# Reordering GpSimd's program in a fused attention and mixture-of-experts block

## The chip, the cores and the metric

One core of a Trainium2 chip runs the whole block. The metric is the device time of one execution in microseconds. Engines: PE (TensorE, PEld its weight loads), DVE (VectorE), ACT (ScalarE), POOL (GpSimd), SP (the queue that issues most transfers).

## The reference

Sixteen sequences of 512 tokens with 256 channels go through one transformer block. `mod` comes from a small product of `silu(c)` and gives six rows per sequence.

```python
h = _layernorm(x) * (1 + ca) + sa
x = x + ga * attention(h)          # 16 heads of 16, rope, softmax, projection
h = _layernorm(x) * (1 + cb) + sb
x = x + gb * ffn(h)                # 16 experts, 4 per token, weighted, plus a shared one
```

The router of the ffn scores 16 experts per token (sigmoid, four groups, best two groups, best four experts) and weights their outputs. The reference applies every expert to every token and combines with zeros for those not picked; the kernel computes only the four picked ones.

## The kernel before

The program runs 19 iterations `b` of 16 slots `e`, each engine's order written out by hand in its own `iteration(b)`. Iteration `b` holds the attention of sequence `b`, the preparation of `b + 1` (q, k, v, rope, splitting into bf16 parts) and the LayerNorm 1 of `b + 2`, the second LayerNorm and the router of `b - 1`, and in each slot one step of the experts.

- **Slots 0 to 5, maxima.** PE computes score tiles in pairs (L1097). Part of them VectorE reduces from PSUM (L1362); four pairs a slot ScalarE copies to SBUF as bf16 (L819), where VectorE folds them with maxima (`fold`, L1377) and reduces. `split_maxima` turns the result into rows for q.
- **Slots 6 and 7, q, k, v of the next sequence.** PE projects, VectorE applies rope, ScalarE copies a bf16 part (`part_copies`, L855), GpSimd subtracts it (`remainders`, L618), twice for each half; SP writes the parts to memory and loads the stacks q and k in slots 11 and 14.
- **Slots 8 to 13, exponentials.** PE computes scores (L1121), ScalarE exponentials (L832), PE multiplies with v (L1133), VectorE normalises by quads (`norm`). Slots 14 and 15 hold the projection and the residual, slot 0 the statistics of the second LayerNorm.

**Second LayerNorm.** VectorE takes the variance in slot 0 (`ln_stats`, L1434), GpSimd its power -0.5 (`rstd`, L622), VectorE writes the normalised rows in slot 1 ahead of its maxima (`second_rows`, L1440), PE turns them in slots 2 and 3, and GpSimd multiplies and adds the modulation in two instructions (`modulate`, L629 and L632), which wait for that turn. The first quad's `norm` in slot 9 waits for `modulate`, because it overwrites `both`, where the modulation's rows lie. **First LayerNorm** of `b + 2`: statistics in slot `LN1_STATS` on VectorE, the power on GpSimd at the head of the same slot in its own order (it waits there until VectorE has reached the end of that slot), rows in slot 11.

**Experts.** Two sequences make a pair `p`. In slot 11 of an even iteration VectorE knows the place of each token and expert (`slots`, L1614). GpSimd then scatters the modulated rows to memory by 32 indirect transfers of 128 rows (`scatter`, L647). SP loads 256 tokens for each of 24 steps (`first_tokens` for the first two, `load_tokens`), PE turns them (`turn_tokens`, L997) one slot ahead of gate and up products, ScalarE takes a tanh, VectorE multiplies (`gated`, L1313), PE turns and multiplies down, ScalarE stores. The first step of a pair is in slot 3 of an odd iteration from 3 on, so its tokens are turned in slot 2. `first_tokens` waits for all 32 transfers. Shared-expert steps lie in slots 4 to 7, routed ones in all others.

**Results.** GpSimd gathers a pair's results in 16 groups `g`: `gather(g)` issues two indirect transfers (L668), `weigh(g - 1)` multiplies and adds (L681, L683, L685); each fourth group ends a quarter with a multiplication by the gate (L689) and an accumulating store (L693). `gathers(p, [..])` does `gather(g)` and `weigh(g - 1)` for each entry. Groups 0 to 10 lie in odd iterations from 5, groups 11 to 15 in even ones from 6. Iteration 16 has its own places.

GpSimd runs all of this in order: power, remainders, gathers, scatter. Semaphores carry the waits between engines.

Of the kernel before, what the change touches and what calls it, by code (L numbers as in the profile page):

```python
# [17 lines left out]
NB, N, C = 16, 512, 256  # L18
# [47 lines left out]
ROWS_SLOT = (5, 9)  # L66
QKV_SLOT, V_SLOT = 6, 7
EXP_GROUPS = {8: 3, 9: 3, 10: 3, 11: 3, 12: 2, 13: 2}
LN1_STATS, LN1_ROWS, LN1_TURN, LN1_SPLIT = 10, 11, (12, 13), 14
TAIL, PROJ = 14, 15  # L70
STACK_SLOT = (11, 14)

# [1 line left out]
NPAIR = NB // 2  # L74
# [4 lines left out]
FIRST_STEP = (3, 3)  # L79
HIN, YST = 2, 2  # L80
GATHERS = PT * TOPK
# [14 lines left out]
def second_norm(b):  # L96

    return (1, 2, 3) if b < NB else (0, 1, 2)
# [50 lines left out]
def routed_next(b, e):  # L149

    step = step_at(b, e + 1) if e + 1 < POS else step_at(b + 1, 0)
    return step[1] if step and step[0] == "routed" else None
# [30 lines left out]
def build(nc, x, cT, wmod, wqkv, qkb, vb, pw, pb, gk, gb, wffn, cosT, sinT, ident_in, tri_in, order_in, counts_in,  # L183
          out):
    ctx = ExitStack()
    with ctx:  # L186
# [259 lines left out]
        def _(sp):  # L446
# [74 lines left out]
            def first_tokens(p):  # L521

                scattered(sp, p)
                for r in range(PAIR_STEPS * p, PAIR_STEPS * p + HIN):
                    if r >= HIN:
                        sp.wait_ge(s_tt, r - HIN + 1)
                    s = r - PAIR_STEPS * p
                    src = hs[p % 2].rearrange("(s t p) c -> s p t c", p=P, t=2)[s]
                    sp.dma_start(hin[r % HIN][:, :, :], src).then_inc(s_hin[r % HIN], 16)
# [11 lines left out]
            def iteration(b):  # L541
                attends, more = b < NB, b + 1 < NB
                for e in range(POS):
                    turned = routed_next(b, e)
                    if turned is not None:
                        load_tokens(turned + HIN)
                    if e == 0:
                        if b == 0:
                            load_x_res(0)
                            load_weights(range(0, WEIGHT_DMAS // 2))  # L550
                        elif b <= NB:
                            load_gate_half(b - 1)
                        if b == 1:
                            write_zeros()
                    if b % 2 and b >= FIRST_STEP[0] and b // 2 - 1 < NPAIR and e == FIRST_STEP[1] - 2:
                        first_tokens(b // 2 - 1)
                    if e == 2:
                        if b + 2 < NB:
                            load_x_ln(b + 2)
                        if b % 2 and b >= 5:  # L560
                            load_gates((b - 5) // 2)
                    if attends and e == ROWS_SLOT[0] + 1:
                        shift_rows(b, 0)
                        if b == 0:
                            load_weights(range(WEIGHT_DMAS // 2, WEIGHT_DMAS))
                    if more and e == V_SLOT:
                        write_parts(b + 1, 0)
                    if attends and e == ROWS_SLOT[1]:
                        shift_rows(b, 1)
                    if e == base_slots(b)[1] and 0 < b <= NB:  # L570
                        store(b - 1)
                        if attends:
                            load_x_res(b)
                    if more and e == V_SLOT + 2:
                        write_parts(b + 1, 1)
                    if more and e in STACK_SLOT:
                        stack(b + 1, STACK_SLOT.index(e))
                    if attends and e == TAIL:
                        load_rows(b)
# [31 lines left out]
        def _(pool):  # L611
            def remainders(n, t, which, members=range(2)):

                for r in members:
                    k = PART_STEPS * n + 4 * t + 2 * which + r
                    pool.wait_ge(s_pa, k + 1)
                    dst = rope_a[t][r] if which == 0 else parts[:, 2, r, :]
                    pool.tensor_tensor(dst, rope_a[t][r], parts[:, which, r, :], ALU.subtract).then_inc(s_pp, 1)  # L618
# [16 lines left out]
            def scatter(p, units):  # L635

                if 0 in units:
                    pool.wait_ge(s_rp, ROUTE_OPS * p + SLOTS_KNOWN)
                    pool.wait_ge(s_md, 4 * p + 4)
                    if p:  # L640
                        scattered(pool, p - 1)
                    pool.wait_ge(s_zero, 16 * ZERO_DMAS)
                    if p >= 2:
                        pool.wait_ge(s_tt, PAIR_STEPS * (p - 1))
                for j in units:
                    at = bass.IndirectOffsetOnAxis(ap=idx[:, p % 3, j:j + 1], axis=0)
                    pool.indirect_dma_start(hs[p % 2], at, rows[:, j // TOPK, :], None).then_inc(s_sc[j // (GATHERS // 2)], 16)  # L647
# [73 lines left out]
            def iteration(b):  # L721
                attends, more = b < NB, b + 1 < NB
                scatters, gathered = {}, {}
                if b % 2 == 0 and 2 <= b <= NB:
                    scatters = {12: range(0, 8), 13: range(8, 16), 14: range(16, 24), 15: range(24, GATHERS)}
                    if b == NB:
                        scatters = {8: range(GATHERS)}
                if b % 2 and b >= 5:
                    gathered = {8: [0], 9: [1], 10: [2, 3], 11: [4, 5], 12: [6, 7], 13: [8], 14: [9], 15: [10]}
                if b % 2 == 0 and b >= 6:  # L730
                    gathered = {8: [11], 9: [12, 13], 10: [14], 11: [15, 16]}
                    if b == NB:
                        gathered = {0: [11], 1: [12], 2: [13], 5: [14, 15, 16]}
                for e in range(POS):
                    if 1 <= b <= NB and e == 0:
                        rstd(b - 1, s_ln2, ve2, rstd2, s_rstd2)
                    if e == LN1_STATS and b + 2 < NB:
                        rstd(b + 2, s_ln1, ve1, rstd1, s_rstd1)
                    if e == 2 and b == 0:
                        rstd(1, s_ln1, ve1, rstd1, s_rstd1)  # L740
                    if 1 <= b <= NB and e == second_norm(b)[2] + 1:
                        modulate(b - 1)
                    if e in scatters:
                        scatter(b // 2 - 1, scatters[e])
                    if e in gathered:
                        gathers((b - 5) // 2, gathered[e])
                    if more and e == QKV_SLOT:
                        remainders(b + 1, 0, 0)
                        remainders(b + 1, 0, 1)
                    if more and e == V_SLOT + 1:  # L750
                        remainders(b + 1, 1, 0)
                        remainders(b + 1, 1, 1)
# [1118 lines left out]
```

## Time and profile before

| what | value |
|---|---|
| median of 3 runs | 2508.53 us (2508.17 to 2512.26) |
| the profiled execution's own time | 2505.6 us |
| its span, first to last instruction | 2503.6 us |
| PE busy | 2025.3 us (81%) |
| DVE busy | 1573.0 us (63%) |
| ACT busy | 1356.6 us (54%) |
| POOL busy | 1094.8 us (44%), 964 instructions |
| granted TensorE clock, mean | 0.912 |

The durations below come from the profiled execution, whose own time lies 2 us outside its span. A busy share is a mean over slots with different limits, so it tells little about one slot. In the rows a group gives the count, the busy time in us, the mean of one in ns, and the idle time of its engine just before, with the instruction that ended most of it. A timeline row gives the start and the length in us, the engine, line and operation, what it writes and reads, how many instructions are merged, and in brackets the idle time before with its releaser. Issues of indirect transfers show on POOL as work; the transfers themselves land later.

### The profile page before, as it was taken

The page shows a single profiled execution, that of the slowest core. Times are in us where ns is not written, and L with a number is a line of the kernel's source. Part 1 is how long each engine was busy: PE and PEld are TensorE (multiplying, and loading weights), DVE is VectorE, ACT ScalarE, POOL GpSimd, SP SyncE. Part 2 cuts the span into 40 slices and gives each one's busy share as a digit, 9 for nine tenths or more (in the row PEclk, how much of TensorE's full clock was granted, in tenths as well). Part 3 has the DMA queues.
Part 4 walks back from the last instruction along what each step waited for, and adds up shares of the span by engine and source line. Part 5 has one row for each costly group of instructions (what it writes and reads, how often), then busy time and mean ns, then how long its engine had stood idle before and what let it go on. Part 6 is the DMA issues. An engine that isn't in the chain of part 4 may idle for free. (4 is left out here: it accounts for less than half of the span.)

```text
span 2503.6 us, 34287 instructions
## 1 busy us (share of the span) xinstructions
PE 2025.3 (81%) x10112; PEld 1137.6 (45%) x10112; DVE 1573.0 (63%) x3213; ACT 1356.6 (54%) x2419; POOL 1094.8 (44%) x964
## 2 busy tenths in 40 slices
PE   4678886999899796979869796987969799797990
PEld 3124242555555443545544454544435455455660
DVE  5547575757685774748665584847747485746552
ACT  1365664666566474646647564664746466561110
POOL 1012025202535365263725455352653637637675
PEclk8598897999999898989989898998989899898995
DMA  2756425252627164262716445271643627234663
GB/s 97 182 98 219 84 60 129 73 133 73 187 84 167 48 155 146 90 154 89 188 60 155 109 123 160 94 159 43 159 143 93 149 78 201 83 112 129 195 178 92
DMA packets 229405, 311.23 MB, mean 124 GB/s; under 512 B 28512, under 2 KB 205024, under 8 KB 222320
## 3 DMA queue, kind: packets, MB, share of 16 engines
q1 hardware_dynamic: 143728, 183.18, 28.2%
q0 software_dynamic: 33280, 75.53, 12.1%
q10 hardware_dynamic: 52224, 50.34, 6.2%
q8 instruction: 93, 1.52, 0.3%
q14 instruction: 80, 0.66, 0.1%
HBM read 169.95 MB, written 138.48 MB: 123 GB/s over the span
## 5 line engine op out<-in xcount | busy, mean ns | idle before, releaser
L832 ACT ACTIVATE pt<-S 128x512 f32<-128x512 f32 x1024 | 549.0, 602 | 71.1 <-PE S L1121 62.3
L1097 PE MATMUL S<-ks,qs 96*128 96x512 bf16 x1024 | 327.9, 428 | 287.9 <-DVE mx L1362 223.1
L819 ACT ACTIVATE pt<-S 128x1024 bf16<-128x1024 f32 x384 | 386.5, 1027 | 288.1 <-PE S L1097 277.3
L974 PE MATMUL GU<-w_s,hT 128*128 x1376 | 356.5, 405 | 11.7 <-ACT hT L786 7.9
L1121 PE MATMUL S<-qs,ks 98*128 98x512 bf16 x1024 | 321.9, 384 | 37.3 <-ACT pt L832 22.2
L1377 DVE TENSOR_TENSOR pt<-pt 128x2048 bf16<-128x2048 bf16 (+3 forms) x384 | 327.2, 852 | 9.3
L974 PEld LDWEIGHTS GU<-w_s,hT 128*128 128x128 f32 x1376 | 275.2, 205 | 65.2 <-issue 25.6
L1097 PEld LDWEIGHTS S<-ks,qs 96*128 96x128 bf16 x1024 | 87.7, 103 | 450.1 <-DVE mx L1362 254.3
L647 POOL DMA_INDIRECT hs<-rows,idx x256 | 251.3, 982 | 92.0 <-issue 76.8
L1133 PE MATMUL S<-pt,v_s 128*32 128x512 f32 x2048 | 274.5, 606 | 0.0
L1030 PE MATMUL Y<-w_s,inT 128*128 (+1 forms) x1024 | 264.6, 386 | 8.7 <-ACT inT L793 6.5
L1313 DVE SCALAR_TENSOR_TENSOR ff<-ff,GU 128x256 f32<-128x256 f32 x234 | 98.0, 419 | 252.5 <-ACT ff L779 251.6
L668 POOL DMA_INDIRECT gat<-ys,idx x224 | 223.3, 997 | 75.6 <-issue 59.1
L1121 PEld LDWEIGHTS S<-qs,ks 98*128 98x128 bf16 x1024 | 92.5, 97 | 349.8 <-ACT pt L832 286.3
L779 ACT ACTIVATE ff<-GU 128x256 f32<-128x256 f32 x234 | 90.4, 386 | 284.0 <-PE GU L974 284.0
L1030 PEld LDWEIGHTS Y<-w_s,inT 128*128 128x128 f32 x1024 | 179.8, 191 | 47.5 <-issue 28.7
L618 POOL TENSOR_TENSOR pt<-pt,parts 128x512 f32<-128x512 f32 x32 | 42.0, 1314 | 355.4 <-ACT parts L855 355.4
L1362 DVE TENSOR_REDUCE mx<-S 128x2 f32<-128x1024 f32 x128 | 156.1, 1219 | 58.4 <-PE S L1097 58.3
L622 POOL TENSOR_TENSOR rstd<-ve,mhalf 128x4 f32<-128x4 f32 x32 | 33.2, 1037 | 337.0 <-DVE ve L1434 336.9
L629 POOL TENSOR_TENSOR rows<-rows,both 128x1024 f32<-128x1024 f32 x16 | 46.4, 2900 | 254.8 <-PE T L1140 254.8
L974 PE MATMUL GU<-w_s,hf 128*128 128x256 f32 x496 | 125.7, 399 | 5.7 <-ACT hf L837 5.7
L1440 DVE TENSOR_SCALAR rows<-xa,mv,rstd 128x256 f32<-128x256 f32 x64 | 22.2, 411 | 170.2 <-POOL rstd L622 170.2
(190 smaller groups left out, 3261.4 us busy)
## 6 DMA issues: line engine op xcount, KB each, us to landing
hin<-hs SPq DMA_DIRECT2D x192, 256.0 KB, 2.9
ys<-yst ACTq DMA_DIRECT2D x192, 256.0 KB, 2.8
part_rows<-parts SPq DMA_DIRECT2D x64, 384.0 KB, 2.7
qs<-part_rows SPq DMA_DIRECT2D x192, 128.0 KB, 5.2
ks<-part_rows SPq DMA_DIRECT2D x192, 128.0 KB, 7.7
hs<-yst SPq DMA_DIRECT2D x8, 1536.0 KB, 13.5
xl<-x SPq DMA_DIRECT2D x16, 512.0 KB, 4.3
xa<-x SPq DMA_DIRECT2D x16, 512.0 KB, 3.8
```

The costliest lines, as they stand in the source:

```text
L647: pool.indirect_dma_start(hs[p % 2], at, rows[:, j // TOPK, :], None).then_inc(s_sc[j // (GATHERS // 2)], 16)
L668: pool.indirect_dma_start(gat[:, g % 2, t, :], None, ys[p % 2], at).then_inc(s_gt[g % 2], 16)
L819: act.activation(tiles_b[e % 2][:, 2 * j:2 * j + 2, :], S4[:, lo:lo + 2, :], ACT.Copy).then_inc(s_ra, 1)
L832: act.activation(pt[:, g % 2, j, :], S[s % 3], ACT.Exp, scale=SM_SCALE).then_inc(s_ex, 1)
L974: mm = pe.matmul(gate_ups[gate_up_bank(n)][:, t * C:(t + 1) * C], tokens[t][c], w_s[:, bass.ds(weights_at[n][t] + c * C, C)], start=(c == ...
L1030: mm = pe.matmul(Y[:, t * C:(t + 1) * C], inT[m % 2][:, t * P:(t + 1) * P], w_s[:, bass.ds(weights_at[m][t] + 2 * C, C)], start=(m == term ...
L1097: mm = pe.matmul(banks[j], qs[0:ROWS, h, q * P:(q + 1) * P], ks[0:ROWS, h, :], start=True, stop=True)
L1121: pe.matmul(S[s % 3], ks[0:ROWS + SHIFT_ROWS, h, kt * P:(kt + 1) * P], qs[0:ROWS + SHIFT_ROWS, h, :], start=True, stop=True).then_inc(s_st, 1)
L1133: mm = pe.matmul(O[32 * j:32 * j + 32, :], v_s[:, b % 2, kt, h * VW:h * VW + 32], pt[:, g % 2, j, :], start=(kt == 0), stop=(kt == TT - 1))
L1313: dve.scalar_tensor_tensor(ff[n % 2][:, :, :], ff[n % 2][:, :, :], 1.0, gu[gate_up_bank(n)][:, :, 0, :], ALU.add, ALU.mult).then_inc(s_fd, 1)
L1362: dve.tensor_reduce(mx[:, 2 * k:2 * k + 2], S4[:, lo:lo + 2, :], AX.X, ALU.max, negate=True).then_inc(s_rd, 1)
L1377: dve.tensor_tensor(tiles[:, :, 0:n], tiles[:, :, 0:n], tiles[:, :, n:2 * n], ALU.max).then_inc(s_fo, 1)
```

## The change

Five things move; no instruction is added or taken away.

- `LN1_STATS` goes from 10 to 8: VectorE's statistics of LayerNorm 1 are made in slot 8, and GpSimd's power stands at the head of slot 9.
- The scatter of a pair starts a slot earlier: eight transfers each in slots 11, 12 and 13 of the even iteration. The last eight move from slot 15 to slot 0 of the odd iteration behind it, behind LN2's power there.
- `modulate` moves from slot 4 to slot 7, behind the first half's remainders (slot 6) and in front of the second half's (slot 8). Iteration 16 keeps its place.
- Gathers: groups 9 and 10 a slot earlier (13 and 14) in odd iterations; in even ones group 11 goes to slot 6, 12 to slot 8, 13 and 14 to slot 9, 15 and the last weights to slot 10.
- SP's `first_tokens` is written at the head of slot 2 and no longer at the end of slot 1.

```diff
--- before.py
+++ after.py
@@ -66,7 +66,7 @@
 ROWS_SLOT = (5, 9)
 QKV_SLOT, V_SLOT = 6, 7
 EXP_GROUPS = {8: 3, 9: 3, 10: 3, 11: 3, 12: 2, 13: 2}
-LN1_STATS, LN1_ROWS, LN1_TURN, LN1_SPLIT = 10, 11, (12, 13), 14
+LN1_STATS, LN1_ROWS, LN1_TURN, LN1_SPLIT = 8, 11, (12, 13), 14
 TAIL, PROJ = 14, 15
 STACK_SLOT = (11, 14)
 
@@ -541,6 +541,8 @@
             def iteration(b):
                 attends, more = b < NB, b + 1 < NB
                 for e in range(POS):
+                    if b % 2 and b >= FIRST_STEP[0] and b // 2 - 1 < NPAIR and e == FIRST_STEP[1] - 1:
+                        first_tokens(b // 2 - 1)
                     turned = routed_next(b, e)
                     if turned is not None:
                         load_tokens(turned + HIN)
@@ -552,8 +554,6 @@
                             load_gate_half(b - 1)
                         if b == 1:
                             write_zeros()
-                    if b % 2 and b >= FIRST_STEP[0] and b // 2 - 1 < NPAIR and e == FIRST_STEP[1] - 2:
-                        first_tokens(b // 2 - 1)
                     if e == 2:
                         if b + 2 < NB:
                             load_x_ln(b + 2)
@@ -722,31 +722,35 @@
                 attends, more = b < NB, b + 1 < NB
                 scatters, gathered = {}, {}
                 if b % 2 == 0 and 2 <= b <= NB:
-                    scatters = {12: range(0, 8), 13: range(8, 16), 14: range(16, 24), 15: range(24, GATHERS)}
+                    scatters = {11: range(0, 8), 12: range(8, 16), 13: range(16, 24)}
                     if b == NB:
                         scatters = {8: range(GATHERS)}
+                if b % 2 and 3 <= b < NB:
+                    scatters = {0: range(24, GATHERS)}
                 if b % 2 and b >= 5:
-                    gathered = {8: [0], 9: [1], 10: [2, 3], 11: [4, 5], 12: [6, 7], 13: [8], 14: [9], 15: [10]}
+                    gathered = {8: [0], 9: [1], 10: [2, 3], 11: [4, 5], 12: [6, 7], 13: [8, 9], 14: [10]}
                 if b % 2 == 0 and b >= 6:
-                    gathered = {8: [11], 9: [12, 13], 10: [14], 11: [15, 16]}
+                    gathered = {6: [11], 8: [12], 9: [13, 14], 10: [15, 16]}
                     if b == NB:
                         gathered = {0: [11], 1: [12], 2: [13], 5: [14, 15, 16]}
                 for e in range(POS):
                     if 1 <= b <= NB and e == 0:
                         rstd(b - 1, s_ln2, ve2, rstd2, s_rstd2)
-                    if e == LN1_STATS and b + 2 < NB:
+                    if e == LN1_STATS + 1 and b + 2 < NB:
                         rstd(b + 2, s_ln1, ve1, rstd1, s_rstd1)
                     if e == 2 and b == 0:
                         rstd(1, s_ln1, ve1, rstd1, s_rstd1)
-                    if 1 <= b <= NB and e == second_norm(b)[2] + 1:
+                    if b == NB and e == second_norm(b)[2] + 1:
                         modulate(b - 1)
                     if e in scatters:
-                        scatter(b // 2 - 1, scatters[e])
+                        scatter((b - b % 2) // 2 - 1, scatters[e])
                     if e in gathered:
                         gathers((b - 5) // 2, gathered[e])
                     if more and e == QKV_SLOT:
                         remainders(b + 1, 0, 0)
                         remainders(b + 1, 0, 1)
+                    if 1 <= b < NB and e == V_SLOT:
+                        modulate(b - 1)
                     if more and e == V_SLOT + 1:
                         remainders(b + 1, 1, 0)
                         remainders(b + 1, 1, 1)
```

## Rows read from the trace of the kernel before

**Rows 1.** The page's costliest groups: VectorE's rows of the second LayerNorm
```profile
L1440 DVE TENSOR_SCALAR rows<-xa,mv,rstd 128x256 f32<-128x256 f32 x64 | 22.2, 411 | 170.2 <-POOL rstd L622 170.2
```

**Rows 2.** Stretches, iteration 4: busy of PE, PEld, DVE, ACT, POOL; clock, DMA, GB/s
```profile
544.00:671.00 127.00, 119.25 (x636) 69.41 (x636) 93.12 (x205) 86.07 (x155) 42.44 (x38) 0.99 0.43 120
```

**Rows 3.** VectorE timeline, iterations 3 to 8 and 12: start, length, idle before
```profile
422.59 0.73 DVE L1440 TENSOR_SCALAR rows<-xa,mv,rstd 128x256 f32<-128x256 f32 x2 [15.58 <-POOL rstd L622]
...
550.07 0.41 DVE L1440 TENSOR_SCALAR rows<-xa,mv,rstd 128x256 f32<-128x256 f32 x1
...
680.46 0.73 DVE L1440 TENSOR_SCALAR rows<-xa,mv,rstd 128x256 f32<-128x256 f32 x2 [4.56 <-POOL rstd L622]
...
824.24 1.06 DVE L1440 TENSOR_SCALAR rows<-xa,mv,rstd 128x256 f32<-128x256 f32 x3 [13.35 <-POOL rstd L622]
...
975.98 0.73 DVE L1440 TENSOR_SCALAR rows<-xa,mv,rstd 128x256 f32<-128x256 f32 x2 [19.55 <-POOL rstd L622]
...
1117.12 0.74 DVE L1440 TENSOR_SCALAR rows<-xa,mv,rstd 128x256 f32<-128x256 f32 x2 [10.81 <-POOL rstd L622]
...
1699.17 0.41 DVE L1440 TENSOR_SCALAR rows<-xa,mv,rstd 128x256 f32<-128x256 f32 x1 [16.50 <-POOL rstd L622]
```

**Rows 4.** GpSimd timeline, slot 14 of iteration 6 to slot 3 of iteration 7
```profile
933.80 1.07 POOL L647 DMA_INDIRECT hs<-rows,idx  x1 [0.30 <-issue]
...
973.84 0.96 POOL L647 DMA_INDIRECT hs<-rows,idx  x1 [0.30 <-issue]
...
974.82 1.05 POOL L622 TENSOR_TENSOR rstd<-ve,mhalf 128x4 f32<-128x4 f32 x1
...
992.06 2.96 POOL L629 TENSOR_TENSOR rows<-rows,both 128x1024 f32<-128x1024 f32 x1 [16.19 <-PE T L1140]
...
995.10 2.67 POOL L632 TENSOR_TENSOR rows<-rows,both 128x1024 f32<-128x1024 f32 x1
```

**Rows 5.** VectorE timeline, slot 0 of iteration 7
```profile
949.84 0.17 DVE L1434 TENSOR_SCALAR ve<-mv 128x4 f32<-128x4 f32 x1
```

**Rows 6.** GpSimd timeline, both powers behind slot 9 of iteration 7
```profile
1060.67 1.05 POOL L622 TENSOR_TENSOR rstd<-ve,mhalf 128x4 f32<-128x4 f32 x1 [12.25 <-DVE ve L1434]
...
1115.97 1.04 POOL L622 TENSOR_TENSOR rstd<-ve,mhalf 128x4 f32<-128x4 f32 x1
```

**Rows 7.** PE timeline, turn of the tokens in slot 2, iterations 4 and 7
```profile
556.10 0.60 PE L997 MATMUL T<-ident,hin 128*128 128x128 f32 x4
...
983.57 0.60 PE L997 MATMUL T<-ident,hin 128*128 128x128 f32 x4
```

**Rows 8.** Chain that ended last, iteration 17: start, length, what
```profile
2335.01 2.40 DMA hs<-rows,idx
...
2337.47 3.05 DMA hin<-hs
```

**Rows 9.** GpSimd timeline, slots 7 to 9 of iteration 8
```profile
1167.46 2.72 POOL L618 TENSOR_TENSOR parts<-pt,parts 128x512 bf16<-128x512 f32 x2 [3.67 <-ACT parts L855]
...
1185.69 0.97 POOL L668 DMA_INDIRECT gat<-ys,idx  x1 [0.15 <-issue]
...
1194.48 1.08 POOL L668 DMA_INDIRECT gat<-ys,idx  x1 [0.30 <-issue]
```

**Rows 10.** VectorE timeline, slots 2 to 5 of iteration 7
```profile
983.32 0.42 DVE L1313 SCALAR_TENSOR_TENSOR ff<-ff,GU 128x256 f32<-128x256 f32 x1 [1.73 <-ACT ff L779]
...
985.25 2.73 DVE L1377 TENSOR_TENSOR pt<-pt 128x2048 bf16<-128x2048 bf16 x4
...
989.66 0.42 DVE L1313 SCALAR_TENSOR_TENSOR ff<-ff,GU 128x256 f32<-128x256 f32 x1 [1.24 <-ACT ff L779]
...
991.59 6.79 DVE L1377 TENSOR_TENSOR pt<-pt 128x2048 bf16<-128x2048 bf16 x4
...
1004.52 0.42 DVE L1313 SCALAR_TENSOR_TENSOR ff<-ff,GU 128x256 f32<-128x256 f32 x1 [0.22 <-ACT ff L779]
```

**Rows 11.** ScalarE timeline, slot 9 of iteration 8
```profile
1182.55 1.15 ACT L855 ACTIVATE parts<-on 128x512 bf16<-128x512 f32 x2
```

## The prediction

> **What bounds the kernel now.** The page comes first: its costliest groups say for each instruction what ended the idle time before it. One row stands out, because the time is large and the instruction small: VectorE writes the rows of the second LayerNorm in 22 us, but sat 170.2 us waiting for GpSimd's power [rows 1]. Next the table of stretches: iteration 4 took 127 us at a granted clock of 0.99, PE busy for 119 of it [rows 2]; it is the pace to come back to, because it has no such wait. Then VectorE's timeline, one row for each kind of iteration: the wait is absent in iteration 4, 15.6 us in iteration 3, 4.6 in 5, 19.6 in 7, and 10.8 to 16.5 in the five even ones from 6 [rows 3]. The reader should see that it is on the path: VectorE runs in order, the maxima of the scores are queued behind those rows, and PE, waiting for the banks, did nothing else either.
>
> GpSimd's timeline says why. In iteration 6 the first of 32 scatter issues starts at 933.80, the last at 973.84, 1.27 us from one to the next in steady pace, and only then comes the power, at 974.82 [rows 4]. Its input was ready at 950.0 (949.84 + 0.17) [rows 5]. In an even iteration the backlog is gathers: LN1's power of iteration 7 idles 12.25 us for VectorE's statistics, and the queue of gathers behind it runs until LN2's power at 1115.97 [rows 6].
>
> **Term 1, even iterations 6, 8, 10, 12, 14.** The statistics of LN1 move from slot 10 to 8, the power from the head of slot 10 to that of 9. By then the variance is older than the remainders of slot 8 that GpSimd still has in front, so the 12.3 us gap (12.2 to 12.5 in the odd iterations from 5) closes and all gathers behind it end that much sooner; the regrouping (8 and 9 in slot 13) has no wait of another engine between its parts and costs nothing. The waits were 13.35, 10.81, 12.3, 16.50 and 12.1, in all 65 [rows 3]; iterations 10 and 14, whose rows are not shown, lie between the others. Less 12.3 each, 1 us is left in iteration 6 and 4 in 12: 60 saved. Behind a wait the engines also need time to get going: in iteration 7 PE's turn of the tokens in slot 2 starts 7.6 us behind the rows (983.57 less 975.98), in iteration 4 6.0 us behind (556.10 less 550.07) [rows 3, 7]. That is 1.6 more for each, 8 in all. Term 1: 68.
>
> **Term 2, odd iterations 3 to 15.** The waits come to 170.2 less 65 and less 1.2 in iteration 16: 104, with 7 x 1.6 for getting going 115. They don't go for nothing. SP loads the first tokens when all 32 transfers have landed, and PE's turn in slot 2 needs those tokens. (SP's own move of that load from slot 1 to 2 passes nothing: no other issue lies between, so it is worth nothing either way.) New chain from the variance: power 1.05 and a gap of 0.2, seven spacings to the last issue 8.9, then from that issue to the landed tokens 5.5 (0.0 at 2335.01; scatter landed and SP awake at 2337.47; tokens 3.05 later) [rows 8]. Together 15.7 us. Undisturbed, iteration 7 would want its rows at 956.43 (975.98 less 19.55) and the turn 6.0 later, 12.5 behind the variance: 3.2 us of new wait. It is 3.3 in iterations 7, 11, 13 and 15, 4.9 in 5 and 9, whose slot 0 is shorter, and 8.7 in 3, which has no routed steps yet: 32 in all.
>
> To that comes what GpSimd is late with the first 24 transfers. Worked out on iteration 8: the first half's remainders end at 1170.2 [rows 9]; then modulate 5.8 [rows 4], gather 12 and the end of a quarter (two products, sum, store) some 8.3 (1185.69 to 1194.48 less a wait) [rows 9], the second half's remainders with ScalarE's copies 5, power 1.2, gathers 13 to 16 with their weights 24: the scatter starts 44.4 behind, at 1214.6, just after its indices are there. 24 transfers take 30.7, so 1245.3, against a variance at 1240.7 that itself shifts by 3.2 (term 4): 1.4 late. The same for the five: 3.4, 1.4, 1.5, 0.8, 0.9, and in iteration 3, whose 32 end at 421.4 against a variance at 405.9, 5. That is 13. VectorE's rows themselves need only the first 16 of the 32 read, which are out in slot 12, so the last eight behind the power hold up nothing but the token load. ScalarE can do 0.7 us of its copies while PE waits, 5 in all. Term 2: 115 less 32 less 13, plus 5: 75.
>
> **Term 3, modulate leaves slot 3.** Where GpSimd's two long products run, VectorE's four folds take 6.79 us, one slot earlier 2.73 [rows 10]. ScalarE hides part: the gating product of slot 3 starts at 989.66 and that of slot 5 at 1004.52, 14.9 us, where two slots at the pace of 6.3 (983.32 to 989.66) are 12.7 [rows 10]. I take 1.9 of these 2.2, in 15 iterations: 28. It stays a gain only if slot 7 to 8 has room. There the folds are over, gating reads PSUM, and the router's small instructions, which are blocked by GpSimd's products already, meet index issues instead; below a bound of 0 loss I take none, above it the whole 2.
>
> The Trainium skill says in "SBUF — State Buffer", "Who interferes with whom", that a VectorE instruction with two SBUF inputs and a GpSimd instruction that reads SBUF exclude each other, and whoever issued first keeps the ports for its whole length. The 6.79 against 2.73 agrees. By that rule alone the delay would only move with modulate, and term 3 would be zero; that is the third rival.
>
> **Term 4, what gets worse.** In even iterations from 6 the second half's remainders now stand behind modulate and a whole quarter's end: 15.5 us from 1170.2 to their first result, 1185.7, where ScalarE's second copies start at 1182.55 [rows 9, 11]. ScalarE then stands, its exponentials queued behind, and PE behind those: 3.1 us in iterations 8, 10 and 14, 1.4 in 6, 0.2 in 12: 11. In odd iterations only a gather's two issues are in front, and 1.3 us of room is left. Gather 11 with the weights of 10 runs right behind LN2's power instead of in slot 8; its 2.4 us of products meet the folds of slot 1, where the rows already fill VectorE: 1.3 each, 6 in all. ln_stats in slot 8 (1.9 us) lies in time that VectorE spends waiting for ScalarE's tanh (1.5 to 2.7 us there); without that cover it would cost 14 x 1.9 = 27. Term 4: 17.
>
> **Sum.** 68 + 75 + 28 - 17 = 154 off 2505.6, the profiled execution's own time: 2351.6. It is 2.9 below the median of the runs; with this, **2354 us**.
>
> **Rivals.**
> 1. *The token load is hidden after all.* For it: the landing of a scatter is in one chain row only, and hin may be waited for less if PE is late in slot 1. Against: the 10.2 us of issues must pass. No new wait: 45 less, 2309. Chance 0.11.
> 2. *GpSimd's chain stays late.* Its room is 0 to 3 us, and gathers wait for their landings, more often when nothing separates them. If it slips by 5 us: even iterations keep 5 x 4, odd ones get 5 x 5, ScalarE's copies stall 2 us in all 14: 73 more, 2427. Chance 0.12.
> 3. *The delay moves along with modulate:* folds, router and statistics lose in slots 7 and 8 what slot 3 gains: 28 more, 2382; if they lose double, 2410. Chance 0.13.
> 4. *Slower:* modulate in slot 7 holds up the second half's remainders, ScalarE's copies and with them the exponentials, in 14 iterations. From 154 / 14 = 11 us each it would decide; the room found is -3.1 to 1.3, so the trace speaks against it. Price if each lost 12: 2522. Chance 0.03.
> 5. *No change:* another engine needs the time anyhow. Iteration 4, with no wait, ran in 127 [rows 2], which speaks against. 2508, chance 0.02.
>
> **Range.** The forecast has 0.59; its own range is 2330 to 2378 (term 3 from 0 to 33, new waits a third either way). Down to rival 1 and up past rival 3 it is **2309 to 2405**; outside lie rival 2, 4, 5 and part of 1. A measurement of this kernel tells about 0.2% (5 us) from no change. Faster 0.95 (forecast, rivals 1 to 3), same 0.02, slower 0.03.
>
> **What would show it.** VectorE's wait for the power before L1440 gone but for 5 us in iterations 6 and 12 and some 5 in 3; the power of odd iterations between scatter 24 and 25; in its place PE waiting 4 to 7 us for tokens in slot 2 of odd iterations (L997 behind hin); folds of slot 3 at 2.7 us; ScalarE (L855) waiting some 3 us for GpSimd's remainders in even iterations. It is wrong if modulate's products hold VectorE in slot 8 so long that gating comes late for PE, if gathers wait longer for their landings now that they follow each other without the gap, or if the scatter, moved up from slots 12 to 15 to slots 11 to 13 beside the loads of stacked q and k and the load of x for the residual on SP's queue, slows those.

## The result and the profile after

The changed kernel takes **2412.9 us** (median of 4 runs, 2403.3 to 2422.9) against 2510.4: a ratio of 0.962, interval 0.958 to 0.967. It is 97 us faster; forecast were 154, and the range ended at 2405. The profiled execution took 2403.3 us (span 2401.3), 102.3 less than the one before, and the sums below are made against that. Lines behind about 750 stand four lower, so L1440 is now L1444.

The waits that the first part of the prediction was about. First the groups of the changed kernel (count, busy us, mean ns, idle before and its releaser), answering to [rows 1]:

```profile
L1444 DVE TENSOR_SCALAR rows<-xa,mv,rstd 128x256 f32<-128x256 f32 x64 | 27.5, 491 | 5.1 <-POOL rstd L622 5.1
L1001 PE MATMUL T<-ident,hin 128*128 128x128 f32 x768 | 120.7, 280 | 36.2 <-DMA hin<-hs 36.2
```

VectorE's 170.2 us are down to 5.1. In their place PE waits 36.2 us for tokens. GpSimd's timeline behind iteration 6 shows both halves of that, answering to [rows 4]:

```profile
911.28 1.07 POOL L647 DMA_INDIRECT hs<-rows,idx  x1 [4.09 <-DVE idx L1618]
...
942.10 0.97 POOL L647 DMA_INDIRECT hs<-rows,idx  x1 [0.30 <-issue]
944.36 1.04 POOL L622 TENSOR_TENSOR rstd<-ve,mhalf 128x4 f32<-128x4 f32 x1 [1.29 <-DVE ve L1438]
945.61 1.03 POOL L647 DMA_INDIRECT hs<-rows,idx  x1 [0.20 <-issue]
...
955.10 0.97 POOL L647 DMA_INDIRECT hs<-rows,idx  x1 [0.30 <-issue]
```

GpSimd now waits for the scatter's indices, and then for the variance: it is ahead of VectorE at both places. 24 transfers, the power, eight more. On VectorE and on PE the same stretch, answering to [rows 3] and [rows 7], iteration 7:

```profile
949.04 1.05 DVE L1444 TENSOR_SCALAR rows<-xa,mv,rstd 128x256 f32<-128x256 f32 x3
```

```profile
960.26 1.12 PE L1001 MATMUL T<-ident,hin 128*128 128x128 f32 x4 [5.03 <-DMA hin<-hs]
```

The rows have no wait, and PE's turn of the tokens begins 5.2 us behind the last issue of the scatter, after 5.0 us of waiting. What comes behind that wait is slow too. Two stretches (from and to, length, busy of PE, PEld, DVE, ACT, POOL, clock, DMA, GB/s), first the start of the turn in iteration 7 of the changed kernel, then the turn up to the gating of slot 3 in the kernel before:

```profile
960.30:964.00 3.70, 3.70 (x12) 2.69 (x13) 0.00 (x0) 1.22 (x3) 0.00 (x0) 0.50 0.42 126
```

```profile
983.60:989.70 6.10, 6.02 (x33) 4.07 (x32) 4.69 (x9) 5.88 (x10) 0.00 (x0) 1.00 0.63 214
```

Behind the wait PE works at a granted clock of 0.50, the level of 1.2 GHz. From the turn to the gating of slot 3 it takes 7.5 to 8.3 us in odd iterations from 5 on; the kernel before took 6.1 in every iteration. Over the whole span the granted clock rose from 0.912 to 0.932.

Slots 2 to 5 of iteration 8 on VectorE, answering to [rows 10]:

```profile
1098.13 0.42 DVE L1317 SCALAR_TENSOR_TENSOR ff<-ff,GU 128x256 f32<-128x256 f32 x1 [1.07 <-ACT ff L783]
1100.06 2.72 DVE L1381 TENSOR_TENSOR pt<-pt 128x2048 bf16<-128x2048 bf16 x4
1104.40 0.42 DVE L1317 SCALAR_TENSOR_TENSOR ff<-ff,GU 128x256 f32<-128x256 f32 x1 [0.72 <-ACT ff L783]
...
1112.72 0.42 DVE L1317 SCALAR_TENSOR_TENSOR ff<-ff,GU 128x256 f32<-128x256 f32 x1 [3.22 <-ACT ff L783]
```

ScalarE in slot 4, the copy of the router's logits:

```profile
1106.67 0.57 ACT L871 COPY nrm<-T 16x512 f32<-16x512 f32 x1 [2.30 <-PE T L1210]
```

The folds of slot 3 take 2.72 us as forecast. But slot 3 (1098.13 to 1104.40) and slot 4 (to 1112.72) together last 14.6 us, where they lasted 14.9. Slot 4 is now 8.3 us long: VectorE waits 3.2 us in it for the tanh, and ScalarE 2.3 us for the logits.

Where the loss is, slots 7 to 9 of iteration 8. VectorE, first in the kernel before, then in the changed one:

```profile
1169.10 1.70 DVE L1377 TENSOR_TENSOR pt<-pt 128x512 bf16<-128x512 bf16 x2
...
1171.28 0.18 DVE L1391 CAST m<-mx 128x32 bf16<-128x32 f32 x1
```

```profile
1135.06 3.75 DVE L1381 TENSOR_TENSOR pt<-pt 128x512 bf16<-128x512 bf16 x2
1139.30 1.85 DVE L1395 CAST m<-mx 128x32 bf16<-128x32 f32 x1
1141.29 0.41 DVE L1317 SCALAR_TENSOR_TENSOR ff<-ff,GU 128x256 f32<-128x256 f32 x1
...
1150.09 4.13 DVE L1438 TENSOR_SCALAR ve<-mv 128x4 f32<-128x4 f32 x1
1154.13 0.41 DVE L1317 SCALAR_TENSOR_TENSOR ff<-ff,GU 128x256 f32<-128x256 f32 x1
```

GpSimd in the changed kernel over the same time:

```profile
1136.12 2.54 POOL L629 TENSOR_TENSOR rows<-rows,both 128x1024 f32<-128x1024 f32 x1
1138.74 2.37 POOL L632 TENSOR_TENSOR rows<-rows,both 128x1024 f32<-128x1024 f32 x1
...
1149.16 2.81 POOL L618 TENSOR_TENSOR on<-on,parts 128x512 f32<-128x512 f32 x2
1151.60 2.58 POOL L618 TENSOR_TENSOR parts<-on,parts 128x512 bf16<-128x512 f32 x2
```

And who waits for it, PE and then ScalarE:

```profile
1142.21 0.44 PE L1017 MATMUL I<-ident,ff 128*128 128x128 f32 x2 [1.25 <-DVE ff L1323]
...
1155.93 0.66 PE L1017 MATMUL I<-ident,ff 128*128 128x128 f32 x2 [2.37 <-DVE mT L1402]
```

```profile
1150.89 0.63 ACT L859 ACTIVATE parts<-on 128x512 bf16<-128x512 f32 x1 [1.46 <-POOL on L618]
```

Under modulate two small folds take 3.75 us where the kernel before has 1.70, and a cast of 32 columns 1.85 where it has 0.18. The folds and the cast are held in this way in every iteration from 3 to 14. Under the remainders the instruction that ends the statistics, on four columns, takes 4.13 instead of 0.17. Gating of slot 9 starts right behind it, with no idle time left, and PE has been waiting for what follows it.

That last row is not typical: in the other iterations the same instruction takes 0.17 to 0.48 us. In the even iterations 6, 10, 12 and 14 an instruction of the router is held in slot 8 instead, in iteration 12 for 5.75 us. It is the same instruction of iteration 10, before and after:

```profile
1467.28 0.17 DVE L1530 TENSOR_TENSOR tmp<-tmp 128x16 f32<-128x16 f32 x1
```

```profile
1417.29 3.54 DVE L1534 TENSOR_TENSOR tmp<-tmp 128x16 f32<-128x16 f32 x1
```

ScalarE waits for the remainders in iterations 8 and 12 alone, 3.3 us in all. The granted clock is 1.00 in slot 7 of iterations 6 to 15 in both kernels, and also in slot 8 of iteration 8, so the holds shown here are not the clock's; in slot 8 of six of those ten iterations it is 0.78 to 0.86 on average (in one, at 0.85, before), and what share of slots 8 and 9 that explains was not separated.

The same told by slots. The lengths are from one gating start (L1313, now L1317) to the next, means over iterations 6 to 15, by parity:

| slots | even, before | even, after | odd, before | odd, after |
|---|---|---|---|---|
| 0 to 2 | 37.6 | 24.3 | 41.5 | 28.6 |
| 3 and 4 | 14.9 | 14.6 | 15.0 | 14.7 |
| 7 | 8.3 | 12.0 | 7.3 | 10.3 |
| 8 | 9.4 | 12.5 | 9.0 | 8.3 |
| 9 to 12 | 37.8 | 35.4 | 36.3 | 35.4 |

### The profile page after: what moved, and what is told of

Same layout as the page of the kernel before. It is cut to its first block and busy times, and to the rows that moved or that the text cites. A ratio compares the mean times of both kernels' runs of the same rounds, so it can differ in the third digit from the quotient of the medians.

```text
span 2401.3 us, 34271 instructions
## 1 busy us (share of the span) xinstructions
PE 2026.7 (84%) x10096; PEld 1133.4 (47%) x10112; DVE 1603.6 (67%) x3213; ACT 1356.7 (56%) x2419; POOL 1093.2 (46%) x964
## 5 line engine op out<-in xcount | busy, mean ns | idle before, releaser
L1101 PE MATMUL S<-ks,qs 96*128 96x512 bf16 x1024 | 316.9, 415 | 126.1 <-DVE mx L1366 56.9
L978 PE MATMUL GU<-w_s,hT 128*128 x1376 | 344.8, 395 | 11.7 <-ACT hT L790 7.9
L618 POOL TENSOR_TENSOR pt<-pt,parts 128x512 f32<-128x512 f32 x32 | 42.0, 1312 | 629.4 <-ACT parts L859 629.4
L647 POOL DMA_INDIRECT hs<-rows,idx x256 | 260.1, 1016 | 140.0 <-issue 74.8
L1381 DVE TENSOR_TENSOR pt<-pt 128x2048 bf16<-128x2048 bf16 (+3 forms) x384 | 306.4, 798 | 9.3
L1317 DVE SCALAR_TENSOR_TENSOR ff<-ff,GU 128x256 f32<-128x256 f32 x234 | 97.7, 418 | 294.0 <-ACT ff L783 293.1
L978 PEld LDWEIGHTS GU<-w_s,hT 128*128 128x128 f32 x1376 | 265.0, 197 | 59.3 <-issue 21.7
L1137 PE MATMUL S<-pt,v_s 128*32 128x512 f32 x2048 | 282.9, 624 | 0.0
L1034 PE MATMUL Y<-w_s,inT 128*128 (+1 forms) x1024 | 272.4, 395 | 8.9 <-ACT inT L797 6.0
L1001 PE MATMUL T<-ident,hin 128*128 128x128 f32 x768 | 120.7, 280 | 36.2 <-DMA hin<-hs 36.2
L790 ACT ACTIVATE hT<-T 128x512 f32<-128x512 f32 x154 | 91.8, 596 | 90.2 <-PE T L1001 90.2
L1017 PE MATMUL I<-ident,ff 128*128 128x128 f32 x512 | 102.3, 282 | 38.5 <-DVE ff L1323 23.0
```

Source lines behind the costliest of these rows:

```text
L978: mm = pe.matmul(gate_ups[gate_up_bank(n)][:, t * C:(t + 1) * C], tokens[t][c], w_s[:, bass.ds(weights_at[n][t] + c * C, C)], start=(c == ...
L1001: mm = pe.transpose(T[:, c * C + t * P:c * C + (t + 1) * P], hin[r % HIN][:, t, c * P:(c + 1) * P], ident[:, :])
L1034: mm = pe.matmul(Y[:, t * C:(t + 1) * C], inT[m % 2][:, t * P:(t + 1) * P], w_s[:, bass.ds(weights_at[m][t] + 2 * C, C)], start=(m == term ...
L1101: mm = pe.matmul(banks[j], qs[0:ROWS, h, q * P:(q + 1) * P], ks[0:ROWS, h, :], start=True, stop=True)
L1137: mm = pe.matmul(O[32 * j:32 * j + 32, :], v_s[:, b % 2, kt, h * VW:h * VW + 32], pt[:, g % 2, j, :], start=(kt == 0), stop=(kt == TT - 1))
L1381: dve.tensor_tensor(tiles[:, :, 0:n], tiles[:, :, 0:n], tiles[:, :, n:2 * n], ALU.max).then_inc(s_fo, 1)
```

## The experiments

All ratios are to the kernel before on the same chip. Times of different rows may lie on different chips, so differences between them are good to 5 to 10 us only, as the intervals tell.

| kernel | us | ratio | interval |
|---|---|---|---|
| changed, again | 2415.2 | 0.964 | 0.961 to 0.967 |
| e1: changed, modulate in slot 4 | 2381.4 | 0.950 | 0.947 to 0.953 |
| e2: changed, statistics in slot 9 | 2423.9 | 0.967 | 0.964 to 0.970 |
| e3: e1 and e2 together | 2405.3 | 0.959 | 0.956 to 0.962 |
| e4: before, modulate in slot 7 | 2520.8 | 1.003 | 1.001 to 1.005 |
| e5: before, new scatter alone | 2493.3 | 0.994 | 0.991 to 0.996 |
| e6: before, statistics in slot 8 alone | 2427.7 | 0.966 | 0.963 to 0.969 |
| e7: e1, gathers 11 and 12 in slots 1 and 2 | 2380.9 | 0.948 | 0.946 to 0.950 |
| e8: e4 and e6 together | 2447.8 | 0.975 | 0.972 to 0.979 |
| e9: changed, gather 12 in slot 9 | 2446.7 | 0.977 | 0.973 to 0.982 |
| e10: before, modulate cut to 16 columns | 2505.3 | 0.999 | 0.997 to 1.001 |
| e11: e1, 28 transfers ahead of the power | 2361.1 | 0.941 | 0.938 to 0.944 |

### The changed kernel again

> The changed kernel itself once more, beside the others of this chip. Its four runs lay between 2403 and 2423 us. Both theories expect a ratio to before of 0.957 to 0.965; a chip on which it lies elsewhere would tell that the spread is the chip's.

2414 to 2424 in six runs. What the change is worth hardly depends on the chip.

### e1: modulate back in slot 4

```diff
-                    if b == NB and e == second_norm(b)[2] + 1:
+                    if 1 <= b <= NB and e == second_norm(b)[2] + 1:
                         modulate(b - 1)
...
-                    if 1 <= b < NB and e == V_SLOT:
-                        modulate(b - 1)
```

> The changed kernel with modulate back in slot 4. Theory A (modulate's two products in slot 7 hold up VectorE's last folds, the small cast and the router's instructions there, and push GpSimd's second remainders back, while in slot 3 their price was hidden by the wait for the router's logits in slot 4): slots 7 to 12 shrink by 3 to 4 us in even iterations and 1.5 in odd ones, slots 3 and 4 together grow by only 0.3: 25 to 45 us faster than the changed kernel, 2360 to 2380. Theory B (the loss sits in LayerNorm 1's statistics in slot 8, whose last instruction the remainders block): a third of that at most, 2390 to 2400. My prediction's term 3 would have it 28 us slower than the changed kernel.

2381, 33 us below the changed kernel. Theory A holds for slots 7 to 12, and the part of the change that I had booked as a gain of 28 is a loss. Slots 7 to 12 fell from 59.9 to 55.8 us in even iterations and from 54.0 to 52.8 in odd ones; slots 3 and 4 grew by 1.0 and 0.3. The edit moves one thing more: gather 11 and the weights of 10, which stand in slot 6 of GpSimd's order, now run behind modulate in slot 4 and not in slot 1. Not all of the 33 need be the price of the two products.

### e2 and e3: the statistics in slot 9

```diff
-LN1_STATS, LN1_ROWS, LN1_TURN, LN1_SPLIT = 8, 11, (12, 13), 14
+LN1_STATS, LN1_ROWS, LN1_TURN, LN1_SPLIT = 9, 11, (12, 13), 14
```

> The changed kernel with LayerNorm 1's statistics in slot 9 and the power at the head of slot 10. Theory B (statistics in slot 8 meet the remainders, the instruction that ends them took 4.13 us instead of 0.17, and the gating of slot 9 comes late for PE): gating in slot 9 comes 3 us sooner in even iterations, 10 to 20 us faster than the changed kernel. Theory A: no change within 5 us, since the products of modulate stay where they are; slower if VectorE's slot 9, filled by the router, has no room for 1.9 us.

> Both moves at once. If A and B are separate losses, the gains of the two single moves add up (35 to 60 us below the changed kernel, near 2350); if both are one collision of GpSimd's products with VectorE in slot 8, the second move adds nothing to the first (2365 to 2380).

2424 and 2405: no gain in the one and 24 us lost in the other, so the statistics are not better off in slot 9. Neither number of e3's expectation came out. Slot 9 is already filled by the router: with the statistics in it, it lasts 15.1 us in e3's even iterations and 10.8 in e1's. Also VectorE's wait for the second LayerNorm's power comes back, 22.0 us in e2 for 5.1, because LayerNorm 1's power and the gathers behind it start a slot later. In e2 slots 7 to 12 of even iterations are 1.4 us shorter than in the changed kernel and slots 0 to 2 are 2.7 longer. So these runs show slot 8 to be the better place for the statistics, but they do not test theory B's collision by itself.

### e4, e6, e8: modulate and statistics, one at a time and together

```diff
 # e4, in GpSimd's iteration
-                    if 1 <= b <= NB and e == second_norm(b)[2] + 1:
+                    if b == NB and e == second_norm(b)[2] + 1:
                         modulate(b - 1)
...
+                    if 1 <= b < NB and e == V_SLOT:
+                        modulate(b - 1)
...
 # e6
-LN1_STATS, LN1_ROWS, LN1_TURN, LN1_SPLIT = 10, 11, (12, 13), 14
+LN1_STATS, LN1_ROWS, LN1_TURN, LN1_SPLIT = 8, 11, (12, 13), 14
...
-                    if e == LN1_STATS and b + 2 < NB:
+                    if e == LN1_STATS + 1 and b + 2 < NB:
```

> The kernel before with modulate alone moved to slot 7. Theory A (the place in slot 7 costs, slot 3 was nearly free): slots 7 to 12 grow by 2 to 4 us in each of 15 iterations, slots 3 and 4 together give back 0.3, and in even iterations the gathers behind it end 2 us later: 30 to 50 us slower than before, 2540 to 2560. My prediction's terms 3 and 4 would have it 11 us faster.

> The kernel before with LayerNorm 1's statistics alone moved to slot 8 and the power to slot 9. GpSimd's gap of 12.3 us in odd iterations and 4 us in even ones closes: even waits (65 us and 8 for getting going) nearly vanish, the scatter starts 4 us sooner and takes 4 us off 6 odd waits: 2415 to 2435. The rival, that statistics in slot 8 collide with the remainders and cost what they give: above 2450.

> The kernel before with LayerNorm 1's statistics in slot 8 and modulate in slot 7, all else as before. modulate in 7 alone cost 8 us, in the changed kernel 33. Theory R (VectorE's idle time in slot 8 was counted twice: it can pay for modulate's lock or for the statistics, not for both): 20 to 30 us above the 2428 of the statistics alone, near 2452. Theory G (the rest of the 33 comes from gather 12 and the quarter's end in slot 8): only 8 above, 2436.

e4 costs 0.3%, 8 us by the ratio, and not 30 to 50. e6 gives 82 us by itself, as expected: the early statistics are most of the whole change. Both together give 2448, 20 us above e6. So modulate in slot 7 costs 8 us without the early statistics and 20 with them, 23 by the ratios. The gap of 12 to 15 us is hardly clear of the intervals. Theory R's number came out; the rows are less clear. The gating of slot 9, iteration 8, in the kernel before:

```profile
1180.10 0.42 DVE L1313 SCALAR_TENSOR_TENSOR ff<-ff,GU 128x256 f32<-128x256 f32 x1 [1.49 <-ACT ff L779]
```

e4, the modulation moved (iteration 8 is at another time):

```profile
1195.31 0.42 DVE L1315 SCALAR_TENSOR_TENSOR ff<-ff,GU 128x256 f32<-128x256 f32 x1
```

e8, both:

```profile
1170.73 0.17 DVE L1436 TENSOR_SCALAR ve<-mv 128x4 f32<-128x4 f32 x1
1170.81 0.41 DVE L1315 SCALAR_TENSOR_TENSOR ff<-ff,GU 128x256 f32<-128x256 f32 x1
```

The mean idle time in front of that gating over iterations 6 to 14, even and odd, is 2.5 and 2.9 us before, 0 and 0.6 in e4, 1.2 and 0.5 in e6, 0 and 0 in e8. The idle time is used up by either move for the most part. But the lengths of slots 7 to 12 do not show that the two moves collide: modulate adds 0.7 and 1.4 us to them (even and odd) in e4 over the kernel before, and 1.0 and 1.3 in e8 over e6. Part of the difference lies outside: slots 0 to 2 of even iterations, where VectorE waits for the power anyhow, are 1.3 us shorter in e4 than before and 0.7 longer in e8 than in e6. Where the 12 us come from stays open.

In the changed kernel the price is 33. What comes on top of e8's 20 is mainly gather 12 with the end of a quarter in slot 8. Slots 7 to 12 of even iterations from 6, in six kernels that have the statistics in slot 8 and differ in the two other loads:

| | gather 12 elsewhere | gather 12 in slot 8 |
|---|---|---|
| modulate in slot 4 | 55.8 (e6), 55.9 (e7) | 55.8 (e1) |
| modulate in slot 7 | 56.8 (e8), 57.5 (e9) | 59.9 (changed) |

Each load alone costs 0 to 1.6 us, both together 4.1. This is where idle time was asked to pay twice: by modulate and the quarter's end, 2.4 to 3.1 us more in each of five iterations, 12 to 15 us.

### e5: the scatter alone

```diff
-                    scatters = {12: range(0, 8), 13: range(8, 16), 14: range(16, 24), 15: range(24, GATHERS)}
+                    scatters = {11: range(0, 8), 12: range(8, 16), 13: range(16, 24)}
...
+                if b % 2 and 3 <= b < NB:
+                    scatters = {0: range(24, GATHERS)}
```

> The kernel before with the scatter alone changed (slots 11 to 13, the last eight in slot 0 behind LN2's power). If the token load is the chain that counts: the gathers in front still end where they did, so all 32 transfers end 1 us later than before, VectorE's wait for the power shrinks by 10 us in odd iterations but PE's wait for the tokens takes its place; 3 us an iteration are left: 2485 to 2495. If the power's wait alone counted: 70 us faster, 2440.

2493, 0.6% below before, inside the first bracket. Putting the power ahead of the last eight transfers exchanges one wait for another; iteration 7 of e5 on VectorE and on PE:

```profile
962.32 1.54 DVE L1442 TENSOR_SCALAR rows<-xa,mv,rstd 128x256 f32<-128x256 f32 x4 [5.68 <-POOL rstd L622]
```

```profile
978.01 1.11 PE L999 MATMUL T<-ident,hin 128*128 128x128 f32 x4 [7.76 <-DMA hin<-hs]
```

VectorE waits 90.8 us for the power in e5, 79 less than before, and PE 45.8 for tokens. By itself the split is worth 17 us. These and e6's 82 make 99, and e1, which has both and the gathers' new places, gains 128; which of these gives the other 29, no run tells apart.

### e7 and e9: where gather 12 goes

```diff
 # e7, on top of e1
-                    gathered = {6: [11], 8: [12], 9: [13, 14], 10: [15, 16]}
+                    gathered = {1: [11], 2: [12], 9: [13, 14], 10: [15, 16]}
 # e9, on top of the changed kernel
-                    gathered = {6: [11], 8: [12], 9: [13, 14], 10: [15, 16]}
+                    gathered = {6: [11], 9: [12, 13, 14], 10: [15, 16]}
```

> The best version so far (the changed kernel with modulate in slot 4) with gathers 11 and 12 of even iterations in slots 1 and 2, where GpSimd stands idle for 20 us. If GpSimd's products hold up VectorE only where VectorE sets the pace (slots 4, 5, 8, 9), slots 8 and 9 shrink by 1 to 2 us in five iterations and slots 1 and 2 hide them: 2368 to 2376. If they cost as much in slots 1 to 3 beside the folds: 2378 to 2386, no gain.

> The changed kernel with gather 12 and the weights of 11 of even iterations in slot 9 instead of slot 8, behind the second remainders. Theory G: even iterations lose their 3 us of ScalarE's wait and the late gating of slot 9: 12 to 20 us faster than the changed kernel, 2396 to 2404. Theory R: under 5 us, 2411 to 2418.

e7 is e1 again, 2381: slot 8 of even iterations is 1.1 us shorter (9.6 for 10.6), slots 9 and 1 are 1.3 and 0.5 longer. e9 fell outside both brackets, 32 us slower than the changed kernel. Gathers 12 to 16 stand in one row behind LN1's power, so the scatter starts late. GpSimd, then PE, iteration 7:

```profile
922.62 1.34 POOL L693 DMA_DIRECT2D out<-acc  x1 [0.30 <-POOL acc L689]
...
954.73 1.05 POOL L622 TENSOR_TENSOR rstd<-ve,mhalf 128x4 f32<-128x4 f32 x1
```

```profile
971.26 1.12 PE L1001 MATMUL T<-ident,hin 128*128 128x128 f32 x4 [6.49 <-DMA hin<-hs]
```

The scatter begins behind 924 where the changed kernel has 911.28, and the power waits for its 24 transfers again: VectorE's rows wait 37.4 us in all, 32 more than in the changed kernel, and PE 48.5 for tokens, 12 more. So GpSimd's order in even iterations has no slack for 8 us. For slot 8 itself theory G was right: the router's instruction (L1534) is back at 0.17 us in every iteration, the end of the statistics too, ScalarE no longer waits for the remainders, and slots 7 to 12 of even iterations take 57.5 us instead of 59.9, 12 us in five. The whole time hides this gain behind the larger loss.

### e10: the price of modulate in slot 4

```diff
-                pool.tensor_tensor(h, h, mod_g.unsqueeze(1).broadcast_to([P, TT, C]), ALU.mult) \
+                h, g1, s1 = h[:, 0, 0:16], mod_g[:, 0:16], mod_s[:, 0:16]
+                pool.tensor_tensor(h, h, g1, ALU.mult) \
...
-                pool.tensor_tensor(h, h, mod_s.unsqueeze(1).broadcast_to([P, TT, C]), ALU.add) \
+                pool.tensor_tensor(h, h, s1, ALU.add) \
```

> The kernel before, modulate in slot 4, but its two products cut to 16 columns of one row group: the modulation of nearly all rows is left out, waits and order stay. It prices the lock on the folds of slot 3 by itself. If the wait for the router's logits in slot 4 hides it (slot 3 from 9.5 to 6.3, slot 4 from 5.3 to 8.3): 0 to 6 us faster than before. By my prediction's term 3: 28 us faster, 2482.

0.999, interval 0.997 to 1.001: without the lock on the folds the kernel before is 3 us faster or the same. VectorE, slots 3 to 5 of iteration 8:

```profile
1128.60 0.42 DVE L1314 SCALAR_TENSOR_TENSOR ff<-ff,GU 128x256 f32<-128x256 f32 x1 [1.31 <-ACT ff L780]
...
1130.53 2.73 DVE L1378 TENSOR_TENSOR pt<-pt 128x2048 bf16<-128x2048 bf16 x4
1134.87 0.42 DVE L1314 SCALAR_TENSOR_TENSOR ff<-ff,GU 128x256 f32<-128x256 f32 x1 [0.72 <-ACT ff L780]
...
1143.19 0.42 DVE L1314 SCALAR_TENSOR_TENSOR ff<-ff,GU 128x256 f32<-128x256 f32 x1 [3.21 <-ACT ff L780]
```

With the folds at 2.73 us, slots 3 and 4 last 14.6 us. Slot 4 lasts 8.3 us in all kernels whose folds are not held up in slot 3; a fold 4 us late falls into that. That the router's logits make it so long is read from the rows of ScalarE's wait; no run takes them out.

### e11: a better split

```diff
 # on top of e1
-                    scatters = {11: range(0, 8), 12: range(8, 16), 13: range(16, 24)}
+                    scatters = {11: range(0, 8), 12: range(8, 16), 13: range(16, 28)}
...
-                    scatters = {0: range(24, GATHERS)}
+                    scatters = {0: range(28, GATHERS)}
```

> The changed kernel with modulate in slot 4 and 28 transfers of the scatter ahead of LN2's power, four behind it. In iterations 9 to 15 the first 24 end 2 us before the variance and VectorE wants its rows only 4.7 us behind it, so four more fit in front and the token load comes 2.5 to 4 us sooner: 10 to 18 us below the 2381 of that kernel, 2364 to 2372. If gathers or indices run late, VectorE's wait for the power comes back and it is the same, 2378 to 2384.

2361, 3 us below the bracket and 5.9% below before: the best version. The group of PE's turns in e11, and one turn of iteration 7:

```profile
L999 PE MATMUL T<-ident,hin 128*128 128x128 f32 x768 | 119.8, 279 | 21.3 <-DMA hin<-hs 21.3
```

```profile
949.17 0.71 PE L999 MATMUL T<-ident,hin 128*128 128x128 f32 x4 [2.51 <-DMA hin<-hs]
```

e1 waits 40.0 us there. VectorE's wait for the power is 13.4 us in all for 12.5, but 8.8 of it now lies in iteration 3, and odd iterations from 5 on have 0.6: there the four transfers filled time in which GpSimd waited for the variance. The even iterations, whose order e11 does not change, wait 2.8 us for it where e1's wait 8.3; why was not traced.

## Why the prediction was wrong, step by step

**What bounds the kernel** was read rightly: 165 of 170 us of waiting are gone. The early statistics alone leave 107.9 (e6), the scatter alone 90.8 (e5).

**Term 1, forecast 68.** Slots 0 to 2 of even iterations fell by 13.3 us each, 67 in all, and that includes the 6 us of collision that term 4 put there. The step held, if anything 5 us small.

**Term 2, forecast 75.** Slots 0 to 2 of odd iterations fell by 12.9 us from 7 on, 65 in five; iterations 3 and 5 gave about nothing where 5 were forecast. The new wait has the place I gave it and less than its size: PE's gaps at that turn are 3.8 to 8.7 us, 35 over seven iterations, where 45 were forecast. So the term should have come out larger, not 10 smaller. It booked 7 x 1.6 = 11 us of getting going as saved, but the new wait has the same price: from the turn on PE needs 7.5 to 8.3 us for 6.1, at a clock that starts at 0.50, some 11 us from iteration 5 on. The remaining 9 have no place in the rows. Mis-sized by 10.

**Term 3, forecast 28: this step failed.** "ScalarE hides part ... I take 1.9 of these 2.2" took the pace of slots 2 and 3, 6.3 us, for slot 4 too. Slot 4 has the router's logits between its products and needs 8.3. I had the length of slot 4 behind a late fold (5.3) and never asked how long it would be without one; no iteration of the trace showed that. Measured: 0.3 us an iteration, 4 in all; e10 prices the same thing at 7 at most.

**Terms 3 and 4, the room in slots 7 and 8: this step failed too.** "There the folds are over ... below a bound of 0 loss I take none" was wrong in slot 7: the last two folds and the cast stood right where modulate starts, and slot 7 grew by 3.7 us or more from iteration 3 to 14 in every run that has modulate there. In slot 8 the router's small instructions were to "meet index issues instead"; in four of five even iterations one of them met the late remainders, pushed back by gather 12's products, and took 3.5 to 5.8 us for 0.17. Term 4 let the end of a quarter in because ScalarE alone would pay for it, and VectorE's idle time before slot 9's gating, 2.5 us, was counted as cover for the statistics while modulate was priced at nothing. The two-by-two table above shows that it can't pay for modulate and the end of a quarter together. Slots 7 to 12 cost 4.4 us in even iterations and 1.5 in odd ones, 30 in ten iterations and some 6 in iterations 3 to 5, where 11 were forecast: 25 more. The 11 themselves were to be ScalarE's wait for the remainders, which came to 3.3 (1.96 in iteration 8, 1.3 in 12, none in 6, 10 and 14); nearly all of the cost came by VectorE.

Together 154 less 24 (term 3), less 25 (slots 7 to 12), less 10, plus 5: 100, against 102.3 measured.

**Rivals.** The third had the mechanism: the delay moves along with modulate. That its doubled form, 2410, lies so near to 2412.9 is partly luck, since it let slot 3 gain 28 and slots 7 and 8 lose 56, where 4 and some 25 more than forecast were measured and term 2 gave 10 less. In this kernel GpSimd's products held VectorE in both places, and what counts is which slot has time. The Trainium skill states in "SBUF — State Buffer", "Who interferes with whom", that casts and tensor_scalar too can take the shared ports; the cast at 1.85 us for 0.18 and the statistics' last instruction at 4.13 for 0.17 in iteration 8 agree. I had weighed that rule against folds and router instructions only. The first rival, a hidden token load, fell: 36.2 us of waits. So did the second, a late GpSimd chain (5.1 us of waits for the power), the fourth and the fifth.

## What to carry to other kernels

Idle time that hides a cost is a budget: write down for each slot who draws on it, and add the draws before calling any of them free. A stall's gain is measured at the next place where all engines meet, not by the length of the slowed instruction: ask what the following slot would last without it. A new wait brings its own time to get going, so don't book that as saved. And when a queue runs in order behind a late input, pull the input forward first (82 us here by itself) and split the queue only then (17 us alone here), at the point where the queue would otherwise wait.

## What the runs showed of the hardware

- A four-column VectorE instruction stood 4.13 us against four GpSimd products in a row (1149.16 to 1154.18), not just against the one that ran when it came. The router's instruction of iteration 10 (1417.29 to 1420.83) likewise stood until both products of the remainders next to it (L618, 2.82 us) had ended, at 1420.78. In these rows back-to-back products kept a waiting instruction out.
- It goes both ways a little: modulate's two products took 2.54 and 2.37 us in slot 7 where slot 3 had 2.96 and 2.67, with VectorE held up in both.
- PE, busy at a granted clock of 1.00 in the turn of the tokens before, worked at 0.50 (1.2 GHz) for the first 3.7 us behind a wait of 5.0 us in iteration 7. A wait of that size cost 1.4 to 2.2 us more than its own length.
- The changed kernel's ten runs spread over 0.9% (2403 to 2424), those of e1 on one chip over 0.25% (2381 to 2387). What makes the former wander was not found.
